# The two real columns of a half spectrum merged into one, and the product behind them in eight tiles

## The chip, the cores and the metric

One Trainium2 chip, all eight of its cores. Each core runs the same program on its own data, with no exchange between the cores. The time is that of the slowest core, in microseconds (us). A kernel's time is the median of several executions; the profile is one more execution, taken on its slowest core.

## What is computed

Two blocks work on an image of 32 x 32 pixels and 384 channels (`x` is 16 images). What the change touches is in the first: a real FFT over the pixels, an eight-block MLP with complex weights on the spectrum, a soft threshold, the inverse FFT and a product with `w_pw2`.

```python
h = jnp.einsum('bhwc,cm->bhwm', x, w_pw1)              # x after a group norm; 384 -> 768
h = star_scale * jnp.maximum(h, 0.0) ** 2 + star_bias
f = jnp.fft.rfft2(h, axes=(1, 2), norm='ortho')        # 32 x 17 frequencies
f = f.reshape(B, H, Wf, NB, BS)                        # 8 blocks of 96 channels
o1r = relu(xr @ w1[0] - xi @ w1[1] + b1[0]);  o1i = relu(xi @ w1[0] + xr @ w1[1] + b1[1])
o2r = softshrink(o1r @ w2[0] - o1i @ w2[1] + b2[0], LAM)
o2i = softshrink(o1i @ w2[0] + o1r @ w2[1] + b2[1], LAM)
fc = (o2r + 1j * o2i).reshape(B, H, Wf, MED)
y = jnp.fft.irfft2(fc, s=(H, W), axes=(1, 2), norm='ortho') + bias   # bias is h
return jnp.einsum('bhwm,mc->bhwc', y, w_pw2)           # 768 -> 384
```

The second block is a small convolution with gates that come from the mean of the normalized output of the first. It needs a group norm of the first block's output, whose statistics appear below as "the group variance".

## The kernel before

**Images.** Each core runs six images in turn, `iteration(0)` to `iteration(5)`: four for the gates, and its own two. There is no scheduler: every engine has a program written by hand, in order, and the engines wait for one another through counting semaphores (`wait_ge`, `then_inc`).

**One image.** TensorE first finishes the image before (inverse over columns, transposes, inverse over rows) in between the first product of this one (`pw1`), then transforms to the frequencies, then runs the block layers in *units*, and then the last product `pw2`. The spectrum has 17 columns of 32 rows, with real and imaginary parts. Columns 0 and 16 of the half spectrum (first and second in the kernel's order, `FREQ`) are the real columns: of their inverse over the rows only the real part enters the output.

**Units.** There are eight, `u` = 0 to 7, and a ninth round, `u` = 8, for what trails. A unit is a pair of blocks (`PAIRS`) and one half of the columns (`SPLIT`: eight columns in the even units, nine in the odd). In round `u` TensorE runs layer 1 of unit `u` (L584, L594) and layer 2 of unit `u - 1` (L610, L620), ScalarE the biased relu of unit `u` (`hidden`, L895), and VectorE the soft threshold of unit `u - 2` (`shrunk`, L1049 and L1053, eight operations). The layer 2 banks come free through `shrunk`.

**The last block of each four.** Its result lies in `last_soft` and is moved by DMA into the rows of three tiles, `mix_soft` (`move_last`, L498, semaphores `pieces_moved`). A group `v` of columns is complete then: v = 2 and 3 for the first four blocks (m = 0), 6 and 7 for the others (m = 1); even v is the first half of the columns.

**High and low parts.** The product with `w_pw2` runs in three passes of a rounded format. ScalarE rounds a group, `mixed_hi(v)` (L902, three operations), and GpSimd takes the remainder, `mixed_lo(v)` (L1441, three operations). In GpSimd's program `mixed_lo(2)`, `mixed_lo(3)`, then `rstd` of the group norm of the image before (L1450, in image 0 the six remainders of `w_pw2`, L1446), then `mixed_lo(6)`, `mixed_lo(7)`.

**The last product.** `pw2` has nine tiles, eight of two columns (128 weight columns) and one of one column (64), each of 18 matmuls of 384 columns (L639 to L641): 3 passes x 6 tiles of channels. Seven tiles take their first half (m = 0), then their second (m = 1), then the two others follow. VectorE takes each tile out, with a bias added (`pw2_out`, L1058), and the inverse over columns (`inverse_cols`) reads them: 24 products of 128 x 128 (L690) with one tile of each three split into L686 and L687, since the real columns stand in one tile and the last column in another. The bias is a product by itself in image 0 (`bias_through`, L628, in round 5) and is copied by VectorE (`bias_carried`).

**The group norm's chain,** from image 1 on. In round 5 VectorE computes four small operations (`within`, L1094 to L1100) after `shrunk` of unit 3. TensorE waits for them with a small matmul (L537, `gst`) between layer 2's two parts. In round 6 VectorE reduces it (`variance`, L1104), GpSimd computes `rstd`, and in round 7 VectorE uses that: `pool_means` (L1133, one operation, images 1 to 4) or `normed_x1` (L1127, three operations, image 5). In image 4 TensorE multiplies the pooled means in round 7.

```python
def rstd(b, var, done):
    pool.wait_ge(var, b + 1)
    g.tensor_tensor(group_rstd, group_var, half_power, ALU.pow).then_inc(done, 1)
```

## Time and profile before

| what | us |
|---|---|
| median of the runs (lowest, highest) | 882.04 (881.96, 884.28) |
| the profiled execution | 885.4 |
| its span, core 6, the slowest | 883.6 |
| spans of the eight cores | 874.3 to 883.6 |
| TensorE, matmuls busy | 834.2 (94%) |
| VectorE busy | 537.8 (61%) |
| GpSimd busy | 272.3 (31%) |
| ScalarE busy | 257.5 (29%) |
| mean granted clock of TensorE on core 6 | 0.98 |

Busy shares are means over stages with different limits. A stage is read from its timeline: what each engine waited for there, and for how long. A row of the timeline may stand for several instructions in succession (x3), and matmuls are pipelined, so that start to start is what one costs. The granted clock is 1.00 at TensorE's full speed of 2.4 GHz and 0.50 at 1.2 GHz.

### The profile page before, as it was taken

To read this page: it belongs to the slowest core of one execution; us is meant where nothing else is said; L and a number is where in the kernel's file an instruction comes from. 1 tells how busy PE (TensorE), PEld (TensorE's weight loads), DVE (VectorE), ACT (ScalarE), POOL (GpSimd) and SP (SyncE) were. 2 spreads that over 40 slices of the span, in tenths; PEclk is the share of its full clock that TensorE was granted. 3 is DMA by queue.
4 is the path that set the end of the run, shared out by engine and by line. 5 is a ranking of instruction groups with operands and counts; after the bars stand their busy time and mean duration, and the time that the engine had idled before them with its cause. 6 is when DMAs were issued, how large, how long until landed. Compare 5 with 4: busy or idle time off the path is not lost.

```text
span 883.6 us, 12839 instructions; the slowest of 8 cores (874.3 to 883.6 us)
## 1 busy us (share of the span) xinstructions
PE 834.2 (94%) x4862; PEld 676.9 (77%) x4862; DVE 537.8 (61%) x1300; ACT 257.5 (29%) x494; POOL 272.3 (31%) x407
## 2 busy tenths in 40 slices
PE   0969999999999999999999999999999999989986
PEld 0966659998659997669997669997669997648952
DVE  4472856366866267866277866277778177752464
ACT  2232332233232233232233232333322333222212
POOL 0351163143233144133243143243242243133000
PEclk9996999999999999999999999999999999999978
DMA  9420100200300200400200401100401100310003
GB/s 238 94 67 7 31 9 20 72 7 14 95 22 15 72 7 14 99 21 21 62 9 17 100 17 42 41 7 20 104 10 42 41 7 20 88 19 17 7 0 143
DMA packets 20001, 38.40 MB, mean 43 GB/s; under 512 B 8516, under 2 KB 9604, under 8 KB 19812
## 3 DMA queue, kind: packets, MB, share of 16 engines
q1 hardware_dynamic: 19940, 37.58, 16.6%
q8 instruction: 40, 0.66, 0.3%
q14 instruction: 21, 0.17, 0.1%
HBM read 24.39 MB, written 3.15 MB: 31 GB/s over the span
## 4 chain that ended last, share of the span: by engine, by line
PE 87%; DVE 7%; DMA 2%; issue 1%; ACT 1%; SPq 1%; POOL 0%; DVEq 0%; ACTq 0%; POOLq 0%
PE bank L584 10%; PE bank L610 9%; PE bank L562 8%; PE bank L639 6%; PE bank L640 6%; PE bank L641 6%; PE bank L551 6%; PE bank L594 6%; PE bank L553 6%; PE bank L552 6%; PE bank L620 5%; PE bank L690 4%; PE bank L713 3%; PE bank L700 2%; PE bank L747 1%; DMA tab<-in_tables 1%
## 5 line engine op out<-in xcount | busy, mean ns | idle before, releaser
L1427 POOL TENSOR_TENSOR hid<-hid 128x384 f32<-128x384 f32 x96 | 86.0, 896 | 223.2 <-ACT hid L869 223.2
L1441 POOL TENSOR_TENSOR mix_lo<-mix_soft,mix_hi 128x512 fp32r<-128x512 f32 (+1 forms) x72 | 95.2, 1355 | 135.0 <-ACT mix_hi L902 135.0
L639 PE MATMUL bank<-w_pw_hi,mix_hi 128*128 128x384 f32 (+1 forms) x324 | 110.7, 342 | 1.0 <-ACT xn_place L923 0.7
L640 PE MATMUL bank<-w_pw_lo,mix_hi 128*128 128x384 f32 (+1 forms) x324 | 109.0, 336 | 0.0
L641 PE MATMUL bank<-w_pw_hi,mix_lo 128*128 128x384 f32 (+1 forms) x324 | 108.9, 336 | 0.0
L551 PE MATMUL bank<-w_pw_hi,xn_hi 128*128 128x384 f32 x288 | 101.9, 354 | 7.2 <-DVE xn_lo L1122 7.2
L610 PE MATMUL bank<-mid,w2x 128*96 128x256 f32 (+1 forms) x384 | 104.9, 407 | 3.9 <-DVE last_soft L1053 2.2
L584 PE MATMUL bank<-spec,w 96*128 96x256 f32 (+1 forms) x384 | 102.2, 411 | 3.4 <-ACT w2y L941 3.4
L553 PE MATMUL bank<-w_pw_hi,xn_lo 128*128 128x384 f32 x288 | 97.8, 340 | 0.0
L552 PE MATMUL bank<-w_pw_lo,xn_hi 128*128 128x384 f32 x288 | 97.7, 339 | 0.0
L584 PEld LDWEIGHTS bank<-spec,w 96*128 96x128 f32 x384 | 71.6, 195 | 25.7 <-issue 13.4
L610 PEld LDWEIGHTS bank<-mid,w2x 128*96 128x96 f32 x384 | 58.2, 165 | 42.7 <-issue 23.5
L1049 DVE SCALAR_TENSOR_TENSOR mix_soft<-bank,above_at,spec 96x256 f32<-96x256 f32 (+1 forms) x144 | 70.3, 488 | 33.5 <-PE bank L620 33.5
L562 PEld LDWEIGHTS bank<-tab,hid 128*128 128x128 f32 x576 | 73.8, 191 | 20.1 <-issue 17.6
L562 PE MATMUL bank<-tab,hid 128*128 128x136 f32 x576 | 83.2, 288 | 4.2 <-DVE mix L1026 4.2
L1014 DVE TENSOR_TENSOR hid<-hid 128x384 f32<-128x384 f32 x48 | 27.8, 580 | 96.2 <-POOL hid L1427 96.2
L869 ACT ACTIVATE hid<-bank 128x384 f32<-128x384 f32 x96 | 47.2, 492 | 134.2 <-PE bank L553 134.2
L441 POOL TENSOR_TENSOR spec<-mix 128x136 f32<-128x136 f32 x72 | 34.3, 497 | 140.5 <-DVE mix L1026 140.5
L1053 DVE SCALAR_TENSOR_TENSOR mix_soft<-bank,below_at,mix_soft 96x256 f32<-96x256 f32 (+1 forms) x144 | 71.6, 497 | 5.1
L895 ACT ACTIVATE mid<-bank,bias1x 128x256 f32<-128x256 f32 (+1 forms) x96 | 46.7, 487 | 87.6 <-PE bank L584 87.6
L1024 DVE TENSOR_TENSOR mix<-bank,mix 128x272 f32<-128x272 f32 x72 | 31.7, 440 | 63.7 <-ACT mix L882 62.5
L639 PEld LDWEIGHTS bank<-w_pw_hi,mix_hi 128*128 128x128 f32 (+1 forms) x324 | 59.0, 182 | 5.1 <-issue 2.5
(168 smaller groups left out, 1322.6 us busy)
## 6 DMA issues: line engine op xcount, KB each, us to landing
xin<-in_x SPq DMA_DIRECT2D x33, 512.0 KB, 6.4
spec<-spec SPq DMA_DIRECT2D x36, 136.0 KB, 2.3
mix_soft<-last_soft SPq DMA_DIRECT2D x36, 72.0 KB, 2.1
mix_soft<-last_soft SPq DMA_DIRECT2D x36, 64.0 KB, 2.7
x_last<-in_x SPq DMA_DIRECT2D x3, 512.0 KB, 6.9
out<-xin SPq DMA_DIRECT2D x6, 256.0 KB, 2.3
out<-x_last SPq DMA_DIRECT2D x6, 256.0 KB, 2.7
hid<-in_w_pw SPq DMA_DIRECT2D x3, 384.0 KB, 13.0
```

Source lines behind the costliest of these rows:

```text
L551: mm(o, hi, w_pw1_hi[:, k, cols], start=(k == 0), stop=False)
L552: mm(o, hi, w_pw1_lo[:, k, cols], start=False, stop=False)
L553: i = mm(o, xn_lo[:, k, t], w_pw1_hi[:, k, cols], start=False, stop=(k == KC - 1))
L562: i = mm(fold_banks(b, tile, parity)[t // 2][:, t % 2 * 2 * NFOLD:(t % 2 + 1) * 2 * NFOLD], hid_m[m][:, 2 * t + 1 - parity, j * P:(j + 1) ...
L584: t = mm(o, w1[:, kb, r, 0:P], spec[:, slot(kb), r, lo:hi], start=(r == 0), stop=(r == 1))
L610: mm(l2_bank[l2_at(n)][0:BS, 0:hi - lo], w2x[:, kb, part * BS:(part + 1) * BS], mid[:, v % 2, i % 2, 0:hi - lo], start=True, stop=False)
L639: mm(o, hi, w_pw2_hi[:, k, :], start=(k == 0), stop=False)
L640: mm(o, hi, w_pw2_lo[:, k, :], start=False, stop=False)
L641: t = mm(o, lo, w_pw2_hi[:, k, :], start=False, stop=(k == 2 * HT - 1))
L1053: v.scalar_tensor_tensor(into, z, below_at[:, kb, part:part + 1], into, ALU.min, ALU.add).then_inc(soft_sb, 1)
L1427: g.tensor_tensor(r, r, r, ALU.mult).then_inc(square_sb, 1)
L1441: g.tensor_tensor(half_of(mix_lo[tile], half), half_of(mix_soft[tile], half), half_of(mix_hi[:, tile], half), ALU.subtract).then_inc(mix_s ...
```

## The change

The two real columns, A and B (each 32 complex values for a channel), enter the output only through the real part of their inverse, the sum over q of Re(q) cos - Im(q) sin. With g(q) = (Re - Im)(q) + (Re + Im)(-q) this is half the sum of g(q) (cos + sin), and g is real. The change forms, in each of the two, the difference and the sum of real and imaginary part, and adds the reversed sum to the difference (`real_columns`, twelve operations on VectorE for each m). The two real columns g fill the place of one complex column, the second of the 17. The product then needs 16 columns: eight tiles of 128 weight columns, and no ninth. The table of the inverse over columns for the first tile now holds cos + sin for the two, so that each step of `inverse_cols` has four products of 128 x 128.

What moves with it:

- `SPLIT` is nine columns and eight, so even units are the wide ones.
- `real_columns(b, 0)` stands in VectorE's round 5, ahead of `within`; `real_columns(b, 1)` behind the last `shrunk`. Both wait for `pieces_moved[0]`.
- ScalarE's `mixed_hi(2)` and `mixed_hi(3)` move from rounds 5 and 6 to rounds 6 and 7. The even groups wait for `real_sb` from VectorE. `mixed_hi` and `mixed_lo` do group 7 ahead of group 6.
- The last product takes the upper four tiles first (`OUT_ORDER`), and the inverse over columns starts when six tiles are out.
- The bias takes a second kind of row for the first tile, and `bias_through` runs twice in image 0, in rounds 5 and 6.

```diff
-SPLIT = ((0, H * (WF // 2)), (H * (WF // 2), NF))
+SPLIT = ((0, H * (WF // 2 + 1)), (H * (WF // 2 + 1), NF))
...
-NP2 = (WF + 1) // 2
+NP2 = WF // 2
+OUT_ORDER = tuple(range(NP2 // 2, NP2)) + tuple(range(NP2 // 2))
...
+def kept_of(a, half):
+
+    lo, hi = SPLIT[half]
+    return a[:, max(lo // H, 1):hi // H]
...
-            def pw2_half(b, i, m):
-
-                pe.wait_ge(mix_sb, SPLITS * b + HT * (2 * m + (1 if 2 * i < SPLIT[0][1] // H else 2)))
-                n = min(2, WF - 2 * i)
+            def pw2_half(b, j, m):
+
+                i = OUT_ORDER[j]
+                lower = 2 * i + 1 < SPLIT[0][1] // H
+                pe.wait_ge(mix_sb, SPLITS * b + HT * (((1, 2), (4, 3))[m][not lower]))
...
-                    pe.wait_ge(pw2_sb, NP2 * b + (NP2 - 1, NP2)[n // 2])
+                    pe.wait_ge(pw2_sb, NP2 * b + (NP2 - 2, NP2)[n // 2])
...
-                    if i == 0:
-                        pair = o[:, 0:P].rearrange("p (h c) -> p h c", c=4)
-                        mm(pair[:, :, 0:2], spectrum_out[0][:, ch], table("col_inv0"), start=True, stop=True)
-                        t = mm(pair[:, :, 2:4], spectrum_out[NP2 - 1][0:2 * H, ch], table("col_inv_last", 2 * H),
-                               start=True, stop=True)
-                    else:
-                        t = mm(o[:, q * P:(q + 1) * P], spectrum_out[i][:, ch], table("col_inv"), start=True, stop=True)
+                    t = mm(o[:, q * P:(q + 1) * P], spectrum_out[i][:, ch], table("col_inv0" if i == 0 else "col_inv"),
+                           start=True, stop=True)
...
-                    if not tail and u == 5:
-                        bias_through()
+                    if not tail and u in (5, 6):
+                        bias_through(u - 5)
...
-                act.wait_ge(soft_sb, 4 * UNITS * b + soft_done(v))
+                m, half = v // 4, v % 2
+                if half:
+                    act.wait_ge(soft_sb, 4 * UNITS * b + soft_done(v))
+                    act.wait_ge(pieces_moved[half], MOVED * (2 * b + m + 1))
+                else:
+                    act.wait_ge(real_sb, HT * (2 * b + m + 1))
...
-                    if u in (5, 6):
-                        mixed_hi(b, u - 3)
+                    if u in (6, 7):
+                        mixed_hi(b, u - 4)
...
+            def real_columns(b, m):
+
+                dve.wait_ge(pieces_moved[0], MOVED * (2 * b + m + 1))
+                for k in range(HT):
+                    both = mix_soft[HT * m + k][:, 0:2]
+                    v.tensor_tensor(parts[:, k, 0], both[:, :, 0], both[:, :, 1], ALU.subtract)
+                    v.tensor_tensor(parts[:, k, 1], both[:, :, 0], both[:, :, 1], ALU.add).then_inc(parts_step, 1)
+                for k in range(HT):
+                    dve.wait_ge(parts_step, HT * (2 * b + m) + k + 1)
+                    to = mix_soft[HT * m + k][:, 1]
+                    v.tensor_tensor(to[:, :, 0:1], parts[:, k, 0, :, 0:1], parts[:, k, 1, :, 0:1], ALU.add)
+                    v.tensor_tensor(to[:, :, 1:H], parts[:, k, 0, :, 1:H], parts[:, k, 1, :, H - 1:0:-1], ALU.add).then_inc(real_sb, 1)
...
+                    if u == 5:
+                        real_columns(b, 0)
...
+                real_columns(b, 1)
...
+                mixed_lo(b, UNITS - 1)
                 mixed_lo(b, UNITS - 2)
-                mixed_lo(b, UNITS - 1)
```

Three queues around units 5 to 7 of image 1, in their order. In brackets stands the semaphore that a row waits for.

VectorE at the end of round 5 (`shrunk` of unit 3, then `within` with `gst`, then unit 4), before:

```order
L1049 SCALAR_TENSOR_TENSOR mix_soft_58<-bank,above_at,spec 96x9x32 [waits l2_ps]
L1053 SCALAR_TENSOR_TENSOR mix_soft_58<-bank,below_at,mix_soft_58 96x9x32 [waits upper_sb]
L1094 TENSOR_REDUCE gst<-bank 128x1 [waits gm2_ps]
L1096 TENSOR_SCALAR gst<-mv,gst 128x3 [waits step2]
L1098 TENSOR_TENSOR gst<-gst 128x3 [waits step2]
L1100 SCALAR_TENSOR_TENSOR gst<-gst,mv 128x3 [waits step2]
L1049 SCALAR_TENSOR_TENSOR mix_soft_59<-bank,above_at,spec 96x8x32 [waits l2_ps]
```

and changed, where `parts` lies in the tile `spec`:

```order
L1058 SCALAR_TENSOR_TENSOR mix_soft_58<-bank,above_at,spec 96x8x32 [waits l2_ps]
L1062 SCALAR_TENSOR_TENSOR mix_soft_58<-bank,below_at,mix_soft_58 96x8x32 [waits upper_sb]
L1069 TENSOR_TENSOR spec<-mix_soft_56 128x64 [waits pieces_moved_0]
L1070 TENSOR_TENSOR spec<-mix_soft_56 128x64
...
L1074 TENSOR_TENSOR mix_soft_56<-spec 128x2 [waits parts_step]
L1075 TENSOR_TENSOR mix_soft_56<-spec 128x2x31
...
L1116 TENSOR_REDUCE gst<-bank 128x1 [waits gm2_ps]
L1118 TENSOR_SCALAR gst<-mv,gst 128x3 [waits step2]
L1120 TENSOR_TENSOR gst<-gst 128x3 [waits step2]
L1122 SCALAR_TENSOR_TENSOR gst<-gst,mv 128x3 [waits step2]
L1058 SCALAR_TENSOR_TENSOR mix_soft_59<-bank,above_at,spec 96x9x32 [waits l2_ps]
```

The twelve operations of `real_columns` stand between the unit's last `shrunk` and `within`.

ScalarE in rounds 5 to 7 (relu `mid`, rounding `mix_hi`), before:

```order
L895 ACTIVATE mid<-bank,bias1y 128x288 [waits l1_ps]
L902 ACTIVATE mix_hi<-mix_soft_56 128x512 [waits pieces_moved_0,soft_sb]
L902 ACTIVATE mix_hi<-mix_soft_57 128x512 [waits pieces_moved_0]
L902 ACTIVATE mix_hi<-mix_soft_58 128x512 [waits pieces_moved_0]
L895 ACTIVATE mid<-bank,bias1x 128x256 [waits l1_ps] x2
L895 ACTIVATE mid<-bank,bias1y 128x256 [waits l1_ps]
L902 ACTIVATE mix_hi<-mix_soft_56 128x576 [waits pieces_moved_1,soft_sb]
```

and changed:

```order
L900 ACTIVATE mid<-bank,bias1x 128x288 [waits l1_ps] x2
L900 ACTIVATE mid<-bank,bias1y 128x288 [waits l1_ps]
L911 ACTIVATE mix_hi<-mix_soft_56 128x512 [waits real_sb]
L911 ACTIVATE mix_hi<-mix_soft_57 128x512
L911 ACTIVATE mix_hi<-mix_soft_58 128x512
L900 ACTIVATE mid<-bank,bias1x 128x256 [waits l1_ps] x2
L900 ACTIVATE mid<-bank,bias1y 128x256 [waits l1_ps]
L911 ACTIVATE mix_hi<-mix_soft_56 128x512 [waits pieces_moved_1,soft_sb]
```

Each rounding has moved one round later: the first waits for `real_sb` behind unit 6's relu, the second stands behind that of unit 7.

GpSimd's remainders of group 3 and `rstd` (`gst`), before:

```order
L1441 TENSOR_TENSOR mix_lo_50<-mix_soft_56,mix_hi 128x576 [waits mix_hi_sb]
L1441 TENSOR_TENSOR mix_lo_51<-mix_soft_57,mix_hi 128x576 [waits mix_hi_sb]
L1441 TENSOR_TENSOR mix_lo_52<-mix_soft_58,mix_hi 128x576 [waits mix_hi_sb]
L1450 TENSOR_TENSOR gst<-gst,small 128x1 [waits var2]
L1441 TENSOR_TENSOR mix_lo_53<-mix_soft_59,mix_hi 128x512 [waits mix_hi_sb]
```

and changed:

```order
L1468 TENSOR_TENSOR mix_lo_50<-mix_soft_56,mix_hi 128x512 [waits mix_hi_sb]
L1468 TENSOR_TENSOR mix_lo_51<-mix_soft_57,mix_hi 128x512 [waits mix_hi_sb]
L1468 TENSOR_TENSOR mix_lo_52<-mix_soft_58,mix_hi 128x512 [waits mix_hi_sb]
L1477 TENSOR_TENSOR gst<-gst,small 128x1 [waits var2]
L1468 TENSOR_TENSOR mix_lo_53<-mix_soft_59,mix_hi 128x512 [waits mix_hi_sb]
```

The order here is the same; the rows of group 3 have 512 elements, not 576, and `rstd` is still behind them.

## Rows read from the trace of the kernel before

**Rows 1.** The page, part 4: share of the chain that ended last, by engine.
```profile
PE 87%; DVE 7%; DMA 2%; issue 1%; ACT 1%; SPq 1%; POOL 0%; DVEq 0%; ACTq 0%; POOLq 0%
```

**Rows 2.** Timeline (start us, us, engine line op, operands, [idle before]), TensorE, image 1, end of product.
```profile
290.00 0.34 PE L639 MATMUL bank<-w_pw_hi,mix_hi 128*64 128x384 f32 x1
...
293.15 2.84 PE L690 MATMUL bank<-tab,spec 128*128 128x128 f32 x24
295.83 0.33 PE L686 MATMUL bank<-tab,spec 128*128 128x64 f32 x2
...
299.94 0.42 PE L551 MATMUL bank<-w_pw_hi,xn_hi 128*128 128x384 f32 x1
```

**Rows 3.** Timeline of all engines, image 0, units 5 to 7.
```profile
111.51 4.03 PE L628 MATMUL bank<-xn_place,bias_rows 128*128 128x384 f32 x12
...
124.79 5.78 POOL L1446 TENSOR_TENSOR w_pw_lo<-xn_place,w_pw_hi 128x384 fp32r<-128x384 f32 x6
...
133.36 0.44 PE L639 MATMUL bank<-w_pw_hi,mix_hi 128*128 128x384 f32 x1
```

**Rows 4.** Timeline of VectorE, image 1, a fold in unit 3.
```profile
233.11 0.22 DVE L443 TENSOR_TENSOR spec<-mix 128x68 f32<-128x68 f32 x1
233.25 0.23 DVE L444 TENSOR_TENSOR spec<-mix 128x68 f32<-128x68 f32 x1
```

**Rows 5.** Timeline of all engines, image 1, units 5 to 8.
```profile
244.80 0.15 DVE L1094 TENSOR_REDUCE gst<-bank 128x1 f32<-128x3 f32 x1
...
245.44 0.16 DVE L1100 SCALAR_TENSOR_TENSOR gst<-gst,mv 128x3 f32<-128x3 f32 x1
...
246.34 0.28 PE L537 MATMUL bank<-gst,tab 128*128 128x3 f32 x2
...
246.66 1.67 ACT L902 ACTIVATE mix_hi<-mix_soft 128x512 fp32r<-128x512 f32 x3 [1.50 <-DMA mix_soft<-last_soft]
...
247.37 3.73 POOL L1441 TENSOR_TENSOR mix_lo<-mix_soft,mix_hi 128x512 fp32r<-128x512 f32 x3 [8.70 <-ACT mix_hi L902]
...
255.86 0.55 POOL L1450 TENSOR_TENSOR gst<-gst,small 128x1 f32<-128x1 f32 x1
...
257.16 0.50 ACT L895 ACTIVATE mid<-bank,bias1y 128x288 f32<-128x288 f32 x1 [0.63 <-PE bank L594]
257.30 0.28 DVE L1133 TENSOR_SCALAR pool_in<-mv,gst 128x3 f32<-128x3 f32 x1
...
259.71 0.48 DVE L1049 SCALAR_TENSOR_TENSOR last_soft<-bank,above_at,spec 96x256 f32<-96x256 f32 x1 [2.14 <-PE bank L620]
```

**Rows 6.** Timeline of all engines, image 5, units 5 to 8.
```profile
771.94 0.28 PE L537 MATMUL bank<-gst,tab 128*128 128x3 f32 x2
...
776.67 1.67 ACT L902 ACTIVATE mix_hi<-mix_soft 128x512 fp32r<-128x512 f32 x3 [5.92 <-DMA mix_soft<-last_soft]
...
778.75 1.08 PE L594 MATMUL bank<-spec,w 96*64 96x256 f32 x8 [3.57 <-ACT mid L895]
...
779.77 3.85 PE L610 MATMUL bank<-mid,w2x 128*96 128x288 f32 x8
...
788.22 2.25 DVE L1127 TENSOR_SCALAR xn_place<-xin,gst 128x1024 f32<-128x1024 f32 x3
```

**Rows 7.** Windows (PE busy, granted clock, DMA share, GB/s) of cores 3 and 7, image 5.
```profile
774.00:790.00 16.00, 13.38 (x66) 1.00 0.00 1
...
774.00:790.00 16.00, 13.94 (x55) 0.79 0.01 2
```

**Rows 8.** Waits (total us, times, longest) of TensorE on core 7, image 5.
```profile
PE bank L594 <- ACT mid L895: 2.1, 1, 2.1
```

**Rows 9.** Timeline of TensorE, image 4, half way through the last product.
```profile
669.89 0.44 PE L639 MATMUL bank<-w_pw_hi,mix_hi 128*128 128x384 f32 x1 [0.25 <-DVE gate_sb L1186]
```

**Rows 10.** Timeline of ScalarE, image 4, unit 5.
```profile
638.91 1.67 ACT L902 ACTIVATE mix_hi<-mix_soft 128x512 fp32r<-128x512 f32 x3 [0.56 <-DMA mix_soft<-last_soft]
```

**Rows 11.** Timeline of VectorE, image 1, the next image's group mean.
```profile
277.36 0.16 DVE L1094 TENSOR_REDUCE gst<-bank 128x1 f32<-128x3 f32 x1 [5.29 <-PE bank L537]
```

More of the change, by code:

```diff
@@ L62 @@
 FREQ = [0, W // 2] + list(range(1, W // 2))
-INV = [(0, 0), (W // 2, 0), (W // 2 - 1, 0), (W // 2 - 1, 1)] + [(f, p) for f in range(1, W // 2 - 1) for p in (0, 1)]
+INV = [(0, 0), (W // 2, 0)] + [(f, p) for f in range(1, W // 2) for p in (0, 1)]
 NFOLD = WF * RT
@@ L99, in dft_constants @@
     average = (group[:, None] == group[None, :]) * (GROUPS / C)
-    last = np.zeros((P, 2 * H))
-    last[:2 * H] = col_inv(FREQ[-1:], INV[2:4])
+    first = np.zeros((2, 2, H, H, 4))
+    for which in range(2):
+        first[0, which, :, :, which] = cos + sin
+    first[1, :, :, :, 2:4] = col_inv(FREQ[2:3], INV[2:4]).reshape(2, H, H, 2)
     pick = np.zeros((P, OWN, E))
@@ L115, in dft_constants @@
         "fold": np.concatenate([fold_table(parity, t) for parity in range(2) for t in range(RT)], axis=1),
-        "col_inv0": col_inv(FREQ[:2], INV[:2]),
-        "col_inv": col_inv(FREQ[2:4], INV[4:8]),
-        "col_inv_last": last,
+        "col_inv0": first.reshape(P, P),
+        "col_inv": col_inv(FREQ[3:5], INV[4:8]),
         "row_inv": np.kron(np.eye(RT), row_inv),
@@ L1297, in iteration @@
                         layer2_bias_rows()
-                    if not tail and u == 6:
-                        bias_carried()
+                    if not tail and u in (6, 7):
+                        bias_carried(u - 6)
                     if tail:
@@ L1436, in mixed_lo @@
             def mixed_lo(b, v):
-                before = sum(len(splits_of(w)) for w in range(v))
+                before = HT * {2: 0, 3: 1, UNITS - 1: 2, UNITS - 2: 3}[v]
                 for n, (tile, half) in enumerate(splits_of(v)):
                     pool.wait_ge(mix_hi_sb, SPLITS * b + before + n + 1)
-                    g.tensor_tensor(half_of(mix_lo[tile], half), half_of(mix_soft[tile], half), half_of(mix_hi[:, tile], half),
+                    g.tensor_tensor(kept_of(mix_lo[tile], half), kept_of(mix_soft[tile], half), kept_of(mix_hi[:, tile], half),
                                     ALU.subtract).then_inc(mix_sb, 1)
```

57 lines of the change are left out of this document (30 added, 27 removed).

## The prediction, made before the changed kernel was run

> **What bounds the kernel now.** I read the page first: 87% of the chain that ended last is TensorE [rows 1]. The kernel runs six images one after the other (0 to 5), and their timelines repeat at a pitch of 131.1 us (the last product begins at 133.36 in image 0 [rows 3], the one of image 1 ends at 293.15 [rows 2]), so one image can be read for five. Then I read image 1 where the diff touches it: the end of the last product [rows 2], the units of the block layers in front of it [rows 5], and after that what is special in image 0 [rows 3], image 4 [rows 9] and image 5 [rows 6 to 8]. The reader is to see that TensorE hardly waits anywhere, so that work taken from it counts in full, and that VectorE, ScalarE and GpSimd hand each other small results in a fixed order whose slack is one to two microseconds. The change takes work from TensorE and reorders the other three.
>
> **What it takes away.** The ninth tile of the last product is 18 matmuls. They run from 290.00 to 293.15 us [rows 2]: 3.15 us, 0.175 us each, although their weights have only 64 columns. So half a tile cost a whole one, and it is gone in six images: 18.9 us. In the inverse over columns, three of the six steps had two small products (L686, L687) where one of 128 x 128 now stands. These three steps take 299.94 - 295.83 = 4.11 us, the three without them 295.83 - 293.15 = 2.68 us [rows 2]. That is 1.43 us an image, 8.6 us in all. Nothing hides either, since the next product follows at once. Gain: 27.5 us.
>
> **The second bias product, image 0.** L628 runs twelve records in 4.03 us [rows 3], some 3.9 without the overlap with what follows; it now runs twice. It also pushes unit 7 back. ScalarE's rounding of the second group of columns (mixed_hi of unit 3) has moved from unit 6 to behind the biased relu of unit 7, which ended at 126.6 (257.66 of image 1 [rows 5] less the pitch) and will end at 130.5. GpSimd then needs 0.7 us to start and 3.73 for three remainders [rows 5], and behind these stand the six weight remainders of 5.78 us [rows 3]: done at 140.7. The last product waits for them and would be due at 133.36 + 3.9 = 137.3. That is a wait of 3.4 us. Image 0 costs 7.3 us.
>
> **First new wait, images 1 to 5: the chain of the group variance.** VectorE now does the sum and reversed sum of the real columns (twelve operations) in unit 5, ahead of the four small operations of `within`. TensorE waits for the last of these at its matmul of 246.34; they ran from 244.80 to 245.60 [rows 5]. The twelve must wait for the DMA that moves the last block's pieces, and this landed only at 246.66, when ScalarE, which waited for it too, began [rows 5]. One such operation was not in the trace. The nearest is 128x68 at 0.14 us start to start (0.22 of duration) [rows 4]; nine of those and three tiny ones at 0.1 give 1.6 us with their semaphore. The reversed read is in no row: below, 1.6; above, if each of the twelve cost its full 0.22 us and the reversed ones twice that, 3.3. I take 1.6, since the row has two inputs and a stride as well. So `within` ends at 246.66 + 1.6 + 0.8 = 249.1 instead of before 246.34. The split of the columns has moved 0.5 us of work ahead of this point (unit 4 is now the wide one), so the loss is 2.3 us. ScalarE's wait for the same DMA was 1.50, 0.68, 1.90 and 0.56 us in images 1 to 4 (first [rows 5], last [rows 10]); the loss follows it: 2.3, 1.5, 2.6, 1.3, together 7.7 us.
>
> The Trainium skill, "Trainium Kernel Development and Optimization", section Key Constraints, says that DMAs from all queues share the same 16 DMA engines and interleave. By it the small moves share the engines with the next image's load ahead of them, and the late landing is not cured by who issues it; the sum stands without this.
>
> **Second new wait, images 1 to 5: the inverse deviation.** GpSimd's queue holds the remainders of unit 3 and, behind them, the `rstd` of the previous image; VectorE waits for that in unit 7, ahead of unit 6's shrinking. Before, `rstd` began at 255.86 and VectorE's operation at 257.30, without a wait [rows 5]. Now the remainders can start only after ScalarE has done unit 7's relu (ending 257.66): 258.3. Three take 3.73, so `rstd` runs from 262.0, and VectorE goes on at 262.6 (0.6 later, as 255.86 with its 0.55 shows), is done with pool_in at 262.85, and starts the shrinking of unit 6 then, not at 259.71 [rows 5]. TensorE's last layer products wait for the banks that this frees. The loss is 3.1 us and 0.1 for the wider unit: 3.2 us in images 1 to 3. In image 4 TensorE also multiplies pool_in itself ahead of unit 6's last products: 4.1 us. Together 13.7 us. Nothing covers this: what is queued behind the waiting operation on VectorE are the eight operations a unit which TensorE waits for.
>
> **Image 5.** The reload of x delays the same DMA to 776.67, while TensorE wants the variance at 771.94 [rows 6]. Before, ScalarE stood in front of that DMA, TensorE lost 3.57 us at 778.75, and some 1.7 more as its next eight records took 3.85 us, in part at half clock. These 5.3 us go, since the rounding is now behind unit 6. In their place: the chain ends at 776.67 + 2.4 = 779.1, a gap of 7.2 us or a loss of 6.7; and for `rstd` the 3.2 us of the other images, with three normalizing operations of 2.25 us [rows 6] in place of the one of 0.28: 5.2 us. Together 6.7 + 5.2 - 5.3 = +6.6 us.
>
> **Small ones.** At the end of image 4 VectorE has 1.6 us more ahead of the gates, for which TensorE already waited 0.25 us [rows 9]: +1.5. Ahead of the other images' group mean VectorE had 5.29 us to spare [rows 11], so its second 1.6 us costs nothing. The remainders of the upper columns now come first and end some 0.5 us before the second half of the product wants them; in image 5, where VectorE ends late, 0.3 us after. The rounding and remainders are otherwise a little smaller and hidden. Sum: +1.8.
>
> **Sum at full clock.** -27.5 + 7.3 + 7.7 + 13.7 + 6.6 + 1.8 = +9.6 us.
>
> **The clock.** In image 5 six of the eight cores waited two to four us at L594, core 6 3.57 [rows 6] and core 7 2.1 [rows 8]. In the 16 us from 774 the mean granted clock was 0.79 on three of them (core 7), 0.89 on two and 1.00 on one (core 3) [rows 7]. TensorE has two levels, 2.4 and 1.2 GHz; 0.79 over 16 us is 6.7 us at the lower one, so 3.4 us of work lost, and 0.89 is 1.8 lost. The mean of the six is 2.3 us. The two cores that hardly waited had 1.00. The changed kernel makes seven gaps of over 3 us (image 0, one each in images 1 to 4, two in image 5) and four of 1.3 to 2.6. Seven at 2.3 are 16 us, and of the four I count 1 us, as part of what follows is not bound by TensorE. That makes +26.6 us. The Trainium skill, "TensorE: Matmul & The Clock Gate", section HAM oscillation, tells of a kernel whose every data wait sent the engine back to its lower clock; the trace agrees in five of six cores.
>
> **How the times follow.** The profiled execution took 885.4 us, 1.8 more than its span of 883.6 and 3.4 more than the median of 882.04; the terms are differences, so I add them to the median: 882.0 + 26.6 = 908.6. I say 909.
>
> **Rivals.**
> - *The waits come, the clock holds.* For it: core 3 kept full clock through its wait [rows 7]. Against: most of the new waits are longer than core 7's. 882.0 + 9.6 = 892, and 889 to 897 with some us for the slowest of eight cores.
> - *The waits come longer.* The reversed read costs double (3.3 us in place of 1.6 in the first wait, and again before the gates: 1.7 x 6 = +10 us) or the half-clock stretches last as on core 7 every time (+8 us): 917 to 927, 922 say. Against: the trace has no slower row of that shape.
> - *Faster.* The one mechanism is that VectorE's two new waits fall in its own idle time (it idled 2.14 us ahead of unit 6's shrinking [rows 5]). Then only the gain, image 0 and the small ones remain, with 0.5 us an image for the first wait: 882.0 - 27.5 + 7.3 + 1.8 + 2.5 = 866. It decides at 18.4 us for all waits of images 1 to 5: below that the kernel is faster. I have 28.0 before the clock. Against: `rstd` stands third in a queue whose first entry cannot start before 258.3.
> - *The tile is not saved.* If TensorE met a wait for evacuated tiles in the inverse over columns, up to 3 us an image would come back. It now asks for six tiles of eight first, two of them left behind it; I hold this for small and keep it in the ranges.
>
> **Chances.** The forecast (waits and clock, 898 to 917) 0.60; clock holds 0.21; longer 0.12; faster 0.06; and 0.01 for a time that happens to fall near the old one. About 0.3% (2.6 us) is what a measurement of this kernel can tell from no change; so faster 0.06, within it 0.02, slower 0.92. The range takes in the forecast, the clock-holds case down to 889 and the start of the longer one up to 922, which leaves some 0.15 outside.
>
> **What would show it.** In the changed kernel's profile: a tile less in the rows of L639 to L641 (288 in place of 324 each) and no 64-column form; an idle time of TensorE at the variance matmul of 1 to 3 us, released by VectorE, seven in image 5; VectorE waiting for GpSimd's `rstd` by some 5 us ahead of pool_in; a wait of 3.4 us at the last product of image 0; stretches at 0.5 behind these, and a mean clock of about 0.93 in place of 0.98. I am wrong if VectorE reaches pool_in with `rstd` done, if the twelve operations end before TensorE asks, or if TensorE stays at full clock through gaps of 3 us.

## The result, and the profile after

The changed kernel took 897.68 us (median of four runs, 895.19 to 900.75), the kernel before 882.77 beside it: 1.0157 of it, 95% interval 1.0132 to 1.0183. That is 14.9 us slower, where 26.6 were forecast.

In some executions the cores of one die run at a lower clock; the comparisons leave these out, and of b1_rounding_late, all seven of whose runs were so, the numbers are from the undisturbed die.

The page of the changed kernel, first its span and part 1, and the chain by engine (which answers to [rows 1]):

```profile
span 893.0 us, 12698 instructions; the slowest of 8 cores (883.3 to 893.0 us)
...
PE 823.0 (92%) x4730; PEld 664.6 (74%) x4730; DVE 554.2 (62%) x1440; ACT 254.7 (29%) x494; POOL 265.9 (30%) x407
...
PE 80%; DVE 10%; DMA 3%; POOL 3%; issue 1%; ACT 1%; SPq 1%; DVEq 0%; ACTq 0%
```

TensorE has 4730 matmuls where it had 4862, and is busy less. Its share of the chain that ended last fell from 87% to 80%, and those of VectorE, GpSimd and the DMA rose: the time goes into its waits. This is the list of TensorE's waits on core 7 (total us, times, longest):

```profile
PE bank L619 <- DVE last_soft L1062: 14.5, 7, 4.9
PE bank L546 <- DMA tab<-in_tables: 12.4, 1, 12.4
PE bank L546 <- DVE gst L1122: 9.6, 7, 5.1
...
PE bank L732 <- DVE pool_in L1155: 3.6, 1, 3.6
...
PE bank L649 <- issue: 2.9, 1, 2.9
...
PE bank L649 <- DVE gate_sb L1208: 1.2, 1, 1.2
```

All but the second (the start of the kernel) are waits that the forecast named: L619 is the last layer product behind the late `rstd`, L546 the variance matmul behind the real columns, L649 the last product of image 0 ("issue", as the profile shows no releaser there) and the gates. The rows left out are in the kernel before as well.

**The first wait**, timelines of VectorE and TensorE, image 1 (answers to [rows 5]):

```profile
250.94 0.22 DVE L1069 TENSOR_TENSOR spec<-mix_soft 128x64 f32<-128x64 f32 x1 [0.78 <-DMA mix_soft<-last_soft]
251.08 0.21 DVE L1070 TENSOR_TENSOR spec<-mix_soft 128x64 f32<-128x64 f32 x1
...
252.17 0.15 DVE L1074 TENSOR_TENSOR mix_soft<-spec 128x2 f32<-128x2 f32 x1
252.24 0.21 DVE L1075 TENSOR_TENSOR mix_soft<-spec 128x62 f32<-128x62 f32 x1
252.37 0.15 DVE L1116 TENSOR_REDUCE gst<-bank 128x1 f32<-128x3 f32 x1
...
253.24 0.38 PE L546 MATMUL bank<-gst,tab 128*128 128x3 f32 x2 [1.34 <-DVE gst L1122]
```

VectorE waits for the DMA, runs twelve operations in 252.37 - 250.94 = 1.43 us, then `within`, and TensorE has stood for 1.34 us. In images 2 to 4 it stood for 0.47 each, in image 5 for 5.06. These are of core 7. The landing of the DMA differs from core to core: over the eight cores the wait was 0.68 to 2.88 us in image 1 (1.5 in the mean), 0.47 to 0.97 in image 4 (0.7), and 3.1 to 5.1 in image 5 (4.0).

**The second wait**, timelines of ScalarE, GpSimd, VectorE and TensorE, image 1:

```profile
264.32 1.66 ACT L911 ACTIVATE mix_hi<-mix_soft 128x512 fp32r<-128x512 f32 x3
...
265.01 3.71 POOL L1468 TENSOR_TENSOR mix_lo<-mix_soft,mix_hi 128x512 fp32r<-128x512 f32 x3 [2.12 <-ACT mix_hi L911]
268.69 0.55 POOL L1477 TENSOR_TENSOR gst<-gst,small 128x1 f32<-128x1 f32 x1
...
269.27 0.29 DVE L1155 TENSOR_SCALAR pool_in<-mv,gst 128x3 f32<-128x3 f32 x1 [4.99 <-POOL gst L1477]
...
270.67 0.64 PE L619 MATMUL bank<-mid,w2x 128*96 128x256 f32 x2 [2.91 <-DVE last_soft L1062]
...
272.61 1.03 PE L619 MATMUL bank<-mid,w2x 128*96 128x256 f32 x2 [0.33 <-DVE last_soft L1062]
273.57 2.03 PE L629 MATMUL bank<-mid,w2y 64*96 64x256 f32 x8
275.53 0.69 PE L649 MATMUL bank<-w_pw_hi,mix_hi 128*128 128x384 f32 x1
```

The reader can follow the hand-over from line to line: rounding, three remainders, `rstd`, pool_in, shrinking, and the product that needs the freed bank. The windows of TensorE (length, PE busy, PEld, DVE, ACT, POOL, granted clock, DMA share, GB/s) show what the clock does behind it:

```profile
250.00:268.00 18.00, 16.41 (x84) 9.55 (x82) 9.78 (x34) 6.34 (x13) 6.71 (x6) 1.00 0.04 11
268.00:276.00 8.00, 4.67 (x15) 2.23 (x16) 5.15 (x12) 0.00 (x0) 1.23 (x2) 0.80 0.11 26
276.00:307.00 31.00, 31.00 (x198) 31.00 (x198) 19.08 (x49) 9.39 (x15) 8.11 (x7) 1.00 0.17 59
```

A mean of 0.80 over 8 us is 3.2 us at the lower level. They don't fall in the gap: the granted clock is still 1.00 when TensorE goes on at 270.67, 0.79 in 271 to 274, 0.50 in 274 to 276, and 1.00 again from 276 on, so that nearly the whole last product runs at full clock.

### The profile page after: what moved, and what is told of

It is laid out like the page before. It is cut to its first block, busy times and chain, and to the rows that moved or that the text cites. A ratio compares the mean times of both kernels' runs of the same rounds, so it can differ in the third digit from the quotient of the medians.

```text
span 893.0 us, 12698 instructions; the slowest of 8 cores (883.3 to 893.0 us)
## 1 busy us (share of the span) xinstructions
PE 823.0 (92%) x4730; PEld 664.6 (74%) x4730; DVE 554.2 (62%) x1440; ACT 254.7 (29%) x494; POOL 265.9 (30%) x407
## 3 DMA queue, kind: packets, MB, share of 16 engines
HBM read 24.39 MB, written 3.15 MB: 31 GB/s over the span
## 4 chain that ended last, share of the span: by engine, by line
PE 80%; DVE 10%; DMA 3%; POOL 3%; issue 1%; ACT 1%; SPq 1%; DVEq 0%; ACTq 0%
PE bank L593 8%; PE bank L619 8%; PE bank L571 8%; PE bank L560 6%; PE bank L562 6%; PE bank L561 6%; PE bank L649 6%; PE bank L650 5%; PE bank L651 5%; PE bank L629 5%; PE bank L603 5%; PE bank L694 4%; PE bank L718 3%; POOL mix_lo L1468 2%; PE bank L705 2%; DVE mix_soft L1062 2%
## 5 line engine op out<-in xcount | busy, mean ns | idle before, releaser
L1468 POOL TENSOR_TENSOR mix_lo<-mix_soft,mix_hi 128x512 fp32r<-128x512 f32 x72 | 89.8, 1278 | 192.7 <-ACT mix_hi L911 192.7
L619 PE MATMUL bank<-mid,w2x 128*96 128x288 f32 (+1 forms) x384 | 111.2, 429 | 15.2 <-DVE last_soft L1062 14.5
L593 PE MATMUL bank<-spec,w 96*128 96x288 f32 (+1 forms) x384 | 104.3, 417 | 3.4 <-ACT w2y L950 3.4
L649 PE MATMUL bank<-w_pw_hi,mix_hi 128*128 128x384 f32 x288 | 100.3, 348 | 4.9 <-issue 2.9
L619 PEld LDWEIGHTS bank<-mid,w2x 128*96 128x96 f32 x384 | 60.9, 173 | 56.8 <-issue 35.5
L650 PE MATMUL bank<-w_pw_lo,mix_hi 128*128 128x384 f32 x288 | 98.2, 341 | 0.0
L651 PE MATMUL bank<-w_pw_hi,mix_lo 128*128 128x384 f32 x288 | 97.9, 340 | 0.0
L593 PEld LDWEIGHTS bank<-spec,w 96*128 96x128 f32 x384 | 72.7, 198 | 26.6 <-issue 13.8
L1058 DVE SCALAR_TENSOR_TENSOR mix_soft<-bank,above_at,spec 96x288 f32<-96x288 f32 (+1 forms) x144 | 70.3, 488 | 34.3 <-PE bank L629 34.3
L900 ACT ACTIVATE mid<-bank,bias1x 128x288 f32<-128x288 f32 (+1 forms) x96 | 46.8, 488 | 119.2 <-PE bank L593 119.2
L1062 DVE SCALAR_TENSOR_TENSOR mix_soft<-bank,below_at,mix_soft 96x288 f32<-96x288 f32 (+1 forms) x144 | 71.6, 497 | 5.1
L649 PEld LDWEIGHTS bank<-w_pw_hi,mix_hi 128*128 128x128 f32 x288 | 55.3, 192 | 8.4 <-issue 5.8
```

The costliest lines, as they stand in the source:

```text
L593: t = mm(o, w1[:, kb, r, 0:P], spec[:, slot(kb), r, lo:hi], start=(r == 0), stop=(r == 1))
L619: mm(l2_bank[l2_at(n)][0:BS, 0:hi - lo], w2x[:, kb, part * BS:(part + 1) * BS], mid[:, v % 2, i % 2, 0:hi - lo], start=True, stop=False)
L649: mm(o, hi, w_pw2_hi[:, k, :], start=(k == 0), stop=False)
L650: mm(o, hi, w_pw2_lo[:, k, :], start=False, stop=False)
L651: t = mm(o, lo, w_pw2_hi[:, k, :], start=False, stop=(k == 2 * HT - 1))
L1062: v.scalar_tensor_tensor(into, z, below_at[:, kb, part:part + 1], into, ALU.min, ALU.add).then_inc(soft_sb, 1)
```

## The experiments

All ran beside the kernel before, which took 883 to 885 us there. "Mean of the cores" is the mean span of the eight cores in the profiled execution, and "busy" that of TensorE's busy time. What is left is idle time. Two kernels with the same matmuls differ in busy time mainly by the clock. The medians are those of the runs compared.

| kernel | median us | of the kernel before (95%) | span, mean | busy | idle |
|---|---|---|---|---|---|
| before | 882.8 | 1 | 878.8 | 833.0 | 45.8 |
| changed | 897.7 | 1.0157 (1.0132, 1.0183) | 888.8 | 819.2 | 69.7 |
| e1_rstd_first | 878.5 | 0.9937 (0.9915, 0.9959) | 871.3 | 814.6 | 56.7 |
| e2_weights_first | 897.3 | 1.0133 (1.0099, 1.0166) | 888.9 | 822.6 | 66.3 |
| e3_within_first | 887.7 | 1.0037 (1.0020, 1.0055) | 881.6 | 818.4 | 63.2 |
| e4_three | 861.6 | 0.9742 (0.9723, 0.9761) | 855.9 | 808.4 | 47.5 |
| e5_tile_back | 878.2 | 0.9932 (0.9910, 0.9953) | 871.9 | 826.1 | 45.8 |
| e6_rstd_second | 875.6 | 0.9909 (0.9888, 0.9930) | 866.0 | 809.8 | 56.2 |
| e7_rstd_third | 882.9 | 0.9988 (0.9973, 1.0002) | 874.1 | 815.6 | 58.5 |
| e10_remainders_wait | 866.1 | 0.9801 (0.9779, 0.9822) | 858.4 | 807.4 | 51.0 |
| e8_reload_last | 859.0 | 0.9730 (0.9712, 0.9748) | 851.5 | 805.1 | 46.4 |
| b2_reload_last | 877.5 | 0.9941 (0.9921, 0.9962) | 872.8 | 829.3 | 43.4 |

**e1: the inverse deviation first.**

```diff
                 mixed_lo(b, 2)
-                mixed_lo(b, 3)
                 if tail:
                     rstd(b - 1, var2, rstd2)
-                else:
+                mixed_lo(b, 3)
+                if not tail:
```

> The changed kernel with one line moved: GpSimd computes the inverse deviation of the previous image ahead of the remainders of unit 3 (mixed_lo of 3), no longer behind them. Theory (second wait): the stretch from the variance matmul to the last product, which grew by 4.2, 3.6, 4.3, 4.1 and 6.7 us in images 1 to 5 in the changed kernel's trace, goes back to 18.1 us in images 1 to 3; about 16 us for four images and 4 to 5 in image 5 come off: 897.7 - 20 = 877 to 878. Theory with the forecast's clock price (2.3 us more for each of five gaps): 897.7 - 20 - 11.5 = 866. Rival (the wait comes from ScalarE's later rounding and the wider unit, not from GpSimd's order): pool_in starts earlier but TensorE's last layer products wait as before, 893 or more.

Measured: 0.9937 against 1.0157, that is 0.0220 x 884 = 19.4 us less. Moving one small operation up by three turns the slower kernel into a faster one. In image 1 (core 0) VectorE no longer waits, and TensorE's gap of 2.91 is 0.22:

```profile
260.61 0.55 POOL L1477 TENSOR_TENSOR gst<-gst,small 128x1 f32<-128x1 f32 x1
...
261.95 0.28 DVE L1155 TENSOR_SCALAR pool_in<-mv,gst 128x3 f32<-128x3 f32 x1
...
265.73 0.64 PE L619 MATMUL bank<-mid,w2x 128*96 128x256 f32 x2 [0.22 <-DVE last_soft L1062]
```

Idle time fell by 13.0 us and busy time by 4.6. So the wait is shown. Its clock is worth about 1 us a gap by the whole busy time. At the place itself it is 1.5: from the variance matmul to the last product the five images took 103.0 us where they had taken 123.4 (mean of the cores), so 20.4 us went, 7.4 more than the idle time. What follows the last product of image 5, which the edit doesn't touch, took 2.6 us more.

**e2: the weight remainders first, image 0.**

```diff
                 mixed_lo(b, 2)
+                if not tail:
+                    for k in range(2 * HT):
+                        w_pw2_rest(k)
                 mixed_lo(b, 3)
                 if tail:
                     rstd(b - 1, var2, rstd2)
-                else:
-                    for k in range(2 * HT):
-                        w_pw2_rest(k)
```

> The changed kernel with one order changed in image 0 alone: GpSimd makes the six weight remainders ahead of the remainders of unit 3. Theory: TensorE's wait of 2.9 us ahead of the last product of image 0 goes; if the half-clock stretch behind it costs 2.5 us as the trace of the product there suggests (33.4 us where 31.0 were due), 897.7 - 5.4 = 892.3. Without a price of the clock: 894.8. Rival (the remainders of unit 3 are then the late ones, as they start only once ScalarE is through unit 7 and the six weight remainders of 5.78 us): 897 or more.

Measured: 2.1 us less than the changed kernel, with intervals that overlap. The wait of 2.94 us is gone and idle time fell by 3.4 us, but busy time rose by 3.4, and the mean span is the same (888.9 for 888.8). In the mean of the cores image 0's stretch from first to last product took 114.7 us for 116.5, and the one from there to the next variance matmul 1.8 less. This is some 3.6 us in image 0, a gain that can't be read from one core alone: this stretch took 113.7 to 119.4 us on the cores of the changed kernel. From the last product of image 5 to the end, however, four of the eight cores now took 81.5 to 84.1 us, where seven in the changed kernel had taken 72. Core 3 was one of the four, at a mean clock of 0.76; core 0 of the same execution took 72 us at 0.96:

```profile
813.00:897.00 84.00, 75.35 (x338) 57.31 (x334) 40.67 (x94) 18.05 (x33) 8.05 (x7) 0.76 0.12 42
```
```profile
815.00:887.00 72.00, 61.89 (x338) 48.63 (x334) 40.58 (x94) 18.04 (x33) 8.10 (x7) 0.96 0.14 49
```

The matmuls are the same 338. This tail takes 72.4 us in the mean of the cores in the changed kernel, 77.4 in e2, 75.1 in e4 and 80.2 in the kernel before (whose tail has half a tile and the small products more), and the edit doesn't touch it. Why the half-clock stretches fall where they do is shown by no run. So the edit alone is inconclusive in the time, and its wait is gone in the trace.

**e3: within before the real columns.**

```diff
-                    if u == 5:
-                        real_columns(b, 0)
...
                         if u == 5:
                             within(b - 1, gm2_ps, small_bank, step2, chain2)
+                    if u == 5:
+                        real_columns(b, 0)
```

> The changed kernel with VectorE's sum and reversed sum of the real columns (first three blocks) moved behind the four small operations of within in unit 5. Theory (first wait): TensorE no longer waits at the variance matmul: 1.3, 0.5, 0.5, 0.5 and 5.1 us go, 897.7 - 7.8 = 890; with 2 to 3 us of clock in image 5: 887 to 888. Rival: in image 5 the DMA of the pieces lands late all the same and VectorE now stands in front of it ahead of the shrinking of unit 4, so TensorE's wait only moves to a layer product: some 3 us less, 895.

Measured: 0.0120 x 884 = 10.6 us less than the changed kernel. TensorE's waits at L546 for `within` of the previous image are gone in all five images, and the second wait stands as before (14.5 us at L619 in seven waits). Idle time fell by 6.5 us. The theory had 7.8, the waits of core 7; in the mean of the cores they were 7.1. In image 5 a part came back at a layer product (the longest new wait for mix_soft is 1.2 us), as the rival said, but only a part.

**e4: all three.** The edits above together.

> The three reorderings together (inverse deviation ahead of the remainders of unit 3, weight remainders ahead of them in image 0, within ahead of the real columns). Theory: all waits that the change brought are gone and what is left is the gain of 27.5 us, the second bias product of 3.9 us and about 2 us of small ones: 882.8 - 27.5 + 3.9 + 2 = 861; between 859 and 866. By the sum of the three single runs it is their sum; if the waits overlap or hand over to each other, it is less than the sum: 868 to 875. If the tile was not worth 18.9 us (something else came in its place), above 870 as well.

Measured: 861.58 us (861.05 to 861.87), where 861 was expected. Now the waits of TensorE (core 6) are those of the kernel before and little else; this is its list without the start of the kernel:

```profile
PE bank L571 <- DVE mix L1035: 4.2, 3, 1.7
PE bank L619 <- DVE mix_soft L1062: 4.1, 9, 1.4
PE bank L593 <- ACT w2y L950: 3.4, 1, 3.4
PE bank L619 <- DVE last_soft L1062: 3.3, 12, 0.3
PE bank L546 <- DVE gst L1122: 1.8, 2, 0.9
```

The three gains alone sum to 19.4 + 2.1 + 10.6 = 32.1 us; together they are 36.7. No run gave the kernel before the same three orders, but none of the three waits is in its trace. The busy time is 24.6 us under that of the kernel before; the forecast's work terms (-27.5 and +3.9) give 23.6.

**e5: one tile put back into e4.**

```diff
-                for k in range(HT * m, HT * (m + 1)):
+                for r, k in enumerate(3 * list(range(HT)) if (j, m) == (0, 0) else range(HT * m, HT * (m + 1))):
...
-                    mm(o, hi, w_pw2_hi[:, k, :], start=(k == 0), stop=False)
+                    mm(o, hi, w_pw2_hi[:, k, :], start=(k == 0 and r == 0), stop=False)
```

> e4_three with 18 more matmuls in each last product (the first half of the first tile is summed three times, so that sum is another). It prices one tile. Theory: nothing hides them, 18 x 0.168 to 0.175 us x 6 = 18.1 to 18.9 us: 1.021 times e4_three, 0.995 of the kernel before. Rival: part of a tile lies in waits for rounded columns (mix_hi, mix_lo) and is free: 10 us or less over e4_three, 0.985 or less of the kernel before.

This kernel's output is another, since it sums the first half of one tile three times; it serves for the time alone. Measured: 0.0190 x 884 = 16.8 us over e4, 17.7 in busy time. From the start of the last product to the next image's first product images 1 to 3 take 33.95 us where e4 takes 30.83: 3.12 us a tile, where the forecast had 3.15 from its row. Nothing hides it, and the rival (10 us or less) is out.

**e6 and e7: the inverse deviation behind one and behind two of the three remainders**, in e4.

```diff
                 if tail:
+                    mixed_lo(b, 3, range(0, 1))
                     rstd(b - 1, var2, rstd2)
+                    mixed_lo(b, 3, range(1, HT))
```

> e4_three with the inverse deviation behind the first of the three remainders of unit 3 (images 1 to 5). With all three ahead TensorE waited some 3.2 us an image in the sum of the forecast; each remainder is 1.24 us. Theory: 0.7 us an image, no half-clock stretch: e4_three + 3 to 4 us, 0.978 of the kernel before. Rival (any wait at that place drops the clock): + 8 to 10 us, 0.985.

> e4_three with the inverse deviation behind two of the three remainders of unit 3. Theory: 2.0 us an image, 10 us in all; if the clock drops behind a gap of that length, another 1 us each as in the changed kernel: e4_three + 10 to 15 us, 0.986 to 0.991 of the kernel before. Rival (only the first remainder matters, since it waits for ScalarE's unit 7): the same as e6_rstd_second.

Measured: 14.8 and 21.7 us over e4. For e6 both expectations were too low, and for e7 too: the first remainder costs more than its 1.24 us. The groups of VectorE's lines of e6, e10 and e4 (count, busy, mean ns, idle before) show why:

```profile
L1155 DVE TENSOR_SCALAR pool_in<-mv,gst 128x3 f32<-128x3 f32 x4 | 4.9, 1218 | 10.2 <-POOL gst L1478 10.2
```
```profile
L1155 DVE TENSOR_SCALAR pool_in<-mv,gst 128x3 f32<-128x3 f32 x4 | 1.2, 290 | 10.2 <-POOL gst L1478 10.2
```
```profile
L1155 DVE TENSOR_SCALAR pool_in<-mv,gst 128x3 f32<-128x3 f32 x4 | 1.1, 275 | 0.0
```

In e6 the same operation on three elements takes 1.22 us instead of 0.28. It starts as GpSimd starts its next remainder (core 5):

```profile
254.94 0.54 POOL L1478 TENSOR_TENSOR gst<-gst,small 128x1 f32<-128x1 f32 x1
255.45 2.48 POOL L1469 TENSOR_TENSOR mix_lo<-mix_soft,mix_hi 128x512 fp32r<-128x512 f32 x2
...
255.52 1.22 DVE L1155 TENSOR_SCALAR pool_in<-mv,gst 128x3 f32<-128x3 f32 x1 [2.55 <-POOL gst L1478]
```

and ends as the first of these two ends. These two kernels also show the clock. In e6, on one core, a gap of 1.41 us in image 1 left it at 1.00 and one of 1.40 in image 2 did not:

```profile
246.00:266.00 20.00, 17.94 (x96) 11.83 (x93) 14.27 (x39) 5.16 (x11) 7.95 (x7) 1.00 0.07 18
374.00:394.00 20.00, 17.93 (x88) 11.13 (x85) 13.54 (x34) 5.03 (x10) 7.95 (x7) 0.91 0.06 15
```

From the variance matmul to the last product these images took 19.38 and 20.53 us; e4 has 18.19. So the gap cost 1.19 us (1.41 - 0.22) and the clock another 1.15. In images 1 to 3 the clock fell behind such a gap in 14 of 24 cases (eight cores). In e7 the gap is 2.62 us and the stretch 22.01 on core 3 in image 1: 2.40 of gap, 1.4 of clock; the mean of the cores is 21.4, so 0.8 of clock.

**e10: in e6, GpSimd waits for VectorE before it goes on.**

```diff
                     rstd(b - 1, var2, rstd2)
+                    if b <= NGATE:
+                        pool.wait_ge(pool_in_ready, b)
+                    else:
+                        pool.wait_ge(x1n_ready, KC * (b - NGATE))
                     mixed_lo(b, 3, range(1, HT))
```

> e6_rstd_second in which GpSimd waits for VectorE's pool_in (in image 5 for the three normalizing operations) before it goes on with the two other remainders of unit 3. In e6_rstd_second pool_in, three elements wide, took 1.22 us beside a running remainder, and 0.28 to 0.29 us where GpSimd was idle (e4_three, the changed kernel). Theory (the two engines shut each other out there): pool_in takes 0.28 again, TensorE's gap of 1.4 us shrinks to some 0.5, and the clock no longer drops: 5 to 9 us less than e6_rstd_second, 0.981 to 0.985 of the kernel before. Rival (the 1.22 us are a latency after the semaphore): pool_in stays at 1.2 us and nothing is gained, 0.991.

Measured: 0.0108 x 884 = 9.5 us less than e6, by an added wait. pool_in is back at 0.29 us (the second group above), and TensorE's gap shrank by the 0.94 us that pool_in lost, from 1.41 to 0.47 (core 4):

```profile
260.36 0.64 PE L619 MATMUL bank<-mid,w2x 128*96 128x256 f32 x2 [0.47 <-DVE last_soft L1062]
```

Behind it the clock stays at 1.00 in images 1 to 3. The rival (a latency of the semaphore) is out.

**e8: the reload of x last**, in e4, and **b2**, the same edit in the kernel before.

```diff
-                if not more:
-                    load(b, x_last, x_again)
                 for m in range(2):
                     move_last(b, m)
+                if not more:
+                    load(b, x_last, x_again)
```

> e4_three with the reload of x for image 5 issued behind the moves of the last block's pieces, no longer ahead of them. In e4_three VectorE still waited 4.84 us for that DMA in image 5 and TensorE 1.35 us at a layer product behind it. Theory (the reload is what delays the small DMA): VectorE's wait goes, TensorE's too, 1.5 to 4 us less than e4_three with the clock, 0.970 of the kernel before; the residual of image 5 doesn't wait for the later reload. Rival (the small DMA is late for another reason, as the load of the next image delays it in images 1 to 4 as well): unchanged, 0.974. Other end: the reload becomes late for the tail, 0.98.

> The kernel before with the same one move of the reload of x. Theory: ScalarE's wait of 3.57 us at image 5 and the half-clock stretch behind it (5.3 us together in the forecast) go: 0.994 of the kernel before. Rival: unchanged, since six of the eight cores differ in that wait already and the time is set by the half-clock stretch of the tail: 0.999 to 1.0.

Measured: e8 1.1 us under e4 (the intervals overlap, and 1.5 to 4 were expected), b2 5.2 us under the kernel before. In e4 VectorE still waited at the place (core 6):

```profile
760.42 0.23 DVE L1069 TENSOR_TENSOR spec<-mix_soft 128x64 f32<-128x64 f32 x1 [4.84 <-DMA mix_soft<-last_soft]
```

In e8 that wait is gone, and image 5 takes 23.3 us from the variance matmul to the last product instead of 26.0 on core 6 and 25.1 in the mean of the cores. In b2 it takes 23.25 instead of 28.56 on core 6: the 5.3 us that the forecast read out of [rows 6]. In the mean of the cores it had taken 26.9, so 3.6 us go. ScalarE now starts its first rounding of the image, which had waited 5.92 us for the DMA, straight after its relu (core 7):

```profile
771.30 0.50 ACT L895 ACTIVATE mid<-bank,bias1y 128x288 f32<-128x288 f32 x1 [0.63 <-PE bank L594]
771.70 1.66 ACT L902 ACTIVATE mix_hi<-mix_soft 128x512 fp32r<-128x512 f32 x3
```

So the reload is what makes the small DMA late in image 5. e8 is the fastest kernel of the study, 2.7% under the kernel before; b2's edit, which the change does not need, is worth 0.6% in the kernel before and 0.1% on top of e4. So with the same reload order on both sides the change with its three orders is worth 2.1% (0.9730 / 0.9941, from two comparisons).

**b1: the later rounding in the kernel before.**

```diff
-                    if u in (5, 6):
-                        mixed_hi(b, u - 3)
+                    if u in (6, 7):
+                        mixed_hi(b, u - 4)
```

> The kernel before, with ScalarE's two roundings (mixed_hi of units 2 and 3) each one round of the layer loop later, as in the changed kernel, and nothing else. It prices the second wait alone in the old kernel. Theory: GpSimd's rstd again stands behind remainders that start only after ScalarE's unit 7, so the waits of e1 (19.3 us by the mean of the cores) come, image 0 gets the wait for the weight remainders (3.4 us, 5 with its clock), and image 5 loses the old wait of ScalarE for the DMA (5.3 us): about +19, 1.02 of the kernel before. Rival (the second wait needs the wider lower group and the real columns too): within 5 us of the kernel before.

Measured: on the undisturbed die of the profiled execution the four cores took 902.8 to 906.4 us, against 874.3 to 883.6 in the kernel before: some 25 us in the mean, more than the 19 expected. Idle time is 19 us more than in the kernel before (64.9 for 45.8) and busy time 6.4. VectorE waits 5.58 us for `rstd` and TensorE 3.59 (core 0, image 1):

```profile
267.94 0.29 DVE L1133 TENSOR_SCALAR pool_in<-mv,gst 128x3 f32<-128x3 f32 x1 [5.58 <-POOL gst L1450]
```
```profile
269.27 1.25 PE L610 MATMUL bank<-mid,w2x 128*96 128x288 f32 x2 [3.59 <-DVE last_soft L1053]
```

The second wait needs nothing of the new columns: one line of order does it, in the old kernel too, where the unit is the longer one. There is no comparison of the medians, so the size stays rough.

## Why the direction was right and the size too large

- **Work taken away (-27.5).** Right. From the start of the last product to the next image's first product e4 takes 30.83 us an image where the kernel before takes 35.50: 4.67, and 4.58 were forecast (3.15 + 1.43). e5 agrees.
- **Image 0 (+7.3).** The wait for the weight remainders was 2.94 us for 3.4. The second bias product is in e4 too: first to last product 115.5 us against 111.1 on core 6, 4.6 more in the mean of the cores, for 3.9. The sum of 7.3 doesn't show, though: the changed kernel took 5.0 us more than the kernel before in this mean, with cores from 113.7 to 119.4. The mean granted clock over this stretch was 0.92 on core 7 and 0.98 on core 5, and the forecast read one core.
- **First wait, images 1 to 4 (7.7).** Mis-sized, 2.8 us measured on core 7 (1.34, 0.47, 0.47, 0.47) and 3.1 in the mean of the cores. The twelve operations were right (1.43 for 1.6). The step that failed is "the loss follows" ScalarE's wait for the DMA: in images 2 to 4 VectorE reached the twelve on core 7 with the DMA landed, without a wait. An arrival seen from one engine of one core in the old schedule was taken for a property of the image. Why the DMA came earlier, measured by VectorE's work, is not shown.
- **Second wait (13.7).** Right in mechanism and size: TensorE's gap was 2.91 us for 3.2, in image 4 3.6 for 4.1. With its clock the stretch grew by 4.2, 3.6, 4.3 and 4.1 us on core 7.
- **Image 5.** The first gap was 5.06 us for 7.2 (4.0 in the mean of the cores), the second 4.89 for 5.2. The old wait is worth 5.3 us on core 6, as b2 shows, and 3.6 in the mean. The clock cost a little more than the two gaps at 2.3 of the forecast: the stretch, less e8's 23.34 and the second gap, leaves 5.3 us in the mean of the cores and 7.1 on core 7, where TensorE had 0.72 of its clock over the 36 us from 785:

```profile
785.00:821.00 36.00, 30.39 (x102) 15.50 (x102) 14.30 (x33) 6.04 (x12) 7.93 (x7) 0.72 0.03 7
```

- **Small ones.** TensorE waited 1.2 us for the gates, 0.95 more than before; the forecast had 1.5 more.
- **Waits in all.** The sum at full clock had 33.2 us of waits (9.6 + 27.5 - 3.9); measured idle time grew by 69.7 - 45.8 = 23.9. These 9.3 us are the larger part of the miss.
- **The clock (+17).** Mis-sized: "Seven at 2.3 are 16 us". Against e4, with the same matmuls, the changed kernel has 819.2 - 808.4 = 10.8 us more busy time, and its mean clock is 0.967, not 0.93. The price itself holds where it was read: on the six cores that waited in image 5 of the kernel before, the stretch less the wait and less b2's 23.25 leaves 2.1 us in the mean. In images 1 to 4 of the changed kernel the stretch, less e4's and less the gap, leaves 2.2, 0.9, 1.4 and 0.4 us in the mean of the cores. Part of the half-clock time there falls where TensorE is paced by VectorE: in the timeline above the pair of 272.61 takes 1.03 us instead of 0.64 and still waits 0.33 for VectorE. In image 0 nothing shows of it beside e4, and the tail behind image 5 took 72 us on seven of eight cores, the shortest that any run shows: 72.4 in the mean, 2.7 less than e4's, which is luck. The Trainium skill, "TensorE: Matmul & The Clock Gate", section HAM oscillation, tells of a kernel in which every wait for data sent the engine back to its lower clock. Here 218 of 221 gaps of 2.6 us and more were followed by it (all runs but b1, all cores, gaps between 100 and 845 us with TensorE at full clock before them), and three were not: two of 2.62 us in e7, and the 2.95 us of image 0 on core 6 of the changed kernel. Of the gaps of 1.4 us in e6 14 of 24 were.
- **Rivals.** "Faster" was to decide at 18.4 us for all waits of images 1 to 5. It needed VectorE's idle time to cover them, and it did not: TensorE's idle time in these images grew by some 20 us (23.9 less 2.94 in image 0 and 0.95 at the gates), and the clock came on top. The margin was small. "The clock holds" (892) is nearer to 897.7 than the forecast's 908.6 is, and 897.7 lies between that rival's 889 to 897 and the forecast's 898 to 917. Yet the clock did fall behind the gaps: waits and clock were both smaller than forecast, and neither case as told came true.

By the mean spans the kernel is 10.0 us slower (888.8 - 878.8), 16.6 less than forecast: 9.3 are the waits, and 7.2 the busy time, for which the forecast had -27.5 + 3.9 + 17 = -6.6 us and which fell by 13.8. The medians differ by 14.9 us. The profiled executions, to which the mean spans belong, differ by 9.8: the changed kernel's is the fastest of its four runs (895.19), that of the kernel before took 885.4.

## What to carry to other kernels

When a step is moved later on one engine, look at what stands behind it in the queue of the next engine: here a 0.55 us operation on one element for another image stood behind three remainders, and its place alone was worth 19 us of 884. Price such a wait as gap plus clock, and take the clock from a place where TensorE is bound in the same way. Before giving up an edit that saves work but comes out slower, list TensorE's waits by releaser; here three of the longest came from three lines of order, and without them the edit is worth 2.6%. And read such a wait on all cores and in all images before it enters a sum: the landing of a DMA and the half-clock stretches differed by several us from core to core.
